# Graph attention: row maxima taken in two halves of 512 sources, and filler matmuls in three other waits

**Profiler page.** How to read it: one execution, slowest core, us unless ns; L and a number is a source line. 1 busy time by engine, 2 the same in 40 slices (tenths; PEclk the granted TensorE clock), 3 DMA queues, 4 the chain that set the end, 5 groups by cost and what they waited for, 6 DMA issues and landing times.

```text
span 323.0 us, 4719 instructions; the slowest of 8 cores (315.3 to 323.0 us)
## 1 busy us (share of the span) xinstructions
PE 301.1 (93%) x1630; PEld 123.6 (38%) x1636; DVE 220.0 (68%) x593; ACT 175.3 (54%) x306; POOL 50.6 (16%) x43
## 2 busy tenths in 40 slices
PE   8499899998899899999999999999999999989994
PEld 3244344344342111222222222221835567445674
DVE  2963756437578765888888897960657957778762
ACT  1404515243555322878888887876116785167770
POOL 4603947912200100000000000000060001100000
PEclk9979999999799755999999999999999999999999
DMA  6998016060004100000000000010000000000010
GB/s 171 319 316 226 39 30 230 0 132 3 1 0 121 29 0 1 2 2 3 0 5 0 2 1 3 17 25 11 0 2 0 0 2 1 0 0 2 0 36 32
DMA packets 5861, 14.23 MB, mean 44 GB/s; under 512 B 1087, under 2 KB 2370, under 8 KB 5838
## 3 DMA queue, kind: packets, MB, share of 16 engines
q1 hardware_dynamic: 5838, 13.93, 15.0%
HBM read 10.73 MB, written 0.52 MB: 35 GB/s over the span
## 4 chain that ended last, share of the span: by engine, by line
PE 66%; DVE 16%; issue 7%; ACT 4%; DMA 4%; SPq 1%; POOL 1%; DVEq 0%
PE banks L1052 9%; PE banks L1150 9%; PE banks L1381 7%; PE banks L1122 7%; PE banks L979 6%; PE banks L934 3%; PE banks L968 3%; DMA q_rows<-maxrow 3%; DVE h_parts L559 2%; PE banks L1288 2%; PE banks L1129 2%; DVE work L670 2%; PE banks L1291 2%; DVE xn L466 2%; PE banks L989 2%
## 5 line engine op out<-in xcount | busy, mean ns | idle before, releaser
L851 ACT ACTIVATE work<-banks,shrink 128x512 f32<-128x512 f32 x128 | 79.1, 687 | 35.6 <-PE banks L1129 35.3
L559 DVE CUSTOM_DVE_ANT_0 h_parts<-banks,noedge 128x512 bf16<-128x512 f32 x128 | 81.7, 688 | 19.8 <-PE banks L1052 18.3
L1052 PE MATMUL banks<-k_rows,q_rows 48*128 48x512 f16 x128 | 45.4, 415 | 2.3 <-DVE rowmax L559 2.1
L1129 PE MATMUL banks<-q_rows,k_rows 50*128 50x512 f16 x128 | 43.5, 400 | 0.0
L1150 PE MATMUL banks<-work,vp 128*32 128x512 f32 x256 | 40.9, 626 | 0.4 <-ACT work L851 0.4
L357 POOL TENSOR_TENSOR rstd<-var,minus_half 128x4 f32<-128x4 f32 x8 | 8.0, 1016 | 173.8 <-DVE var L460 173.8
L1381 PE MATMUL banks<-wh,work 128*128 128x129 f32 x256 | 35.0, 285 | 0.0
L382 POOL TENSOR_SCALAR noedge_t<-stage 128x1024 bf16<-128x1024 int32 x8 | 29.5, 3684 | 22.7 <-DMA stage<-in_adj_t 22.2
L1381 PEld LDWEIGHTS banks<-wh,work 128*128 128x128 f32 x256 | 30.4, 191 | 5.3 <-issue 3.6
L670 DVE SCALAR_TENSOR_TENSOR work<-banks,fcol,work 128x512 f32<-128x512 f32 x32 | 23.3, 748 | 10.3 <-PE banks L1288 10.3
L1122 PE MATMUL banks<-noedge_t,identb_s 64*64 64x512 bf16 x128 | 27.9, 432 | 0.3
(11 more groups left out here) (191 smaller groups left out, 382.4 us busy)
## 6 DMA issues: line engine op xcount, KB each, us to landing
stage<-in_adj SPq DMA_DIRECT2D x8, 512.0 KB, 12.2
stage<-in_adj_t SPq DMA_DIRECT2D x8, 512.0 KB, 6.9
crossed<-noedge_t SPq DMA_DIRECT2D x2, 512.0 KB, 6.0
late_s<-in_late_pack SPq DMA_DIRECT2D x1, 995.5 KB, 17.1
gru_s<-in_gru_pack SPq DMA_DIRECT2D x1, 643.0 KB, 7.6
q_rows<-qp SPq DMA_DIRECT2D x6, 96.0 KB, 3.3
k_rows<-kp SPq DMA_DIRECT2D x6, 96.0 KB, 3.4
xs<-in_x SPq DMA_DIRECT2D x1, 512.0 KB, 4.4
```

The source lines that it names most:

```text
L559: v.tensor_tensor_reduce(junk[:, n % 2, 0:HALF], psum[:, bank, :], noedge[:, t, halves[h]], 1.0, LOWEST, ALU.add, ALU.max, rowmax[:, h, hp ...
L851: a.activation(work[:, n % PROBS, :], psum[:, score_at(n), :], ACT.Exp, scale=shrink[:]).then_inc(S["prob_ready"], 1)
L1052: return mm(psum[:, slot_bank(slot_at[use]), :], q_rows[rows, hp, t * P:(t + 1) * P], k_rows[rows, hp, halves[h]], start=True, stop=True)
L1129: mm(psum[:, score_at(n), :], k_rows[rows, hp, kt * P:(kt + 1) * P], q_rows[rows, hp, halves[half]], start=False, stop=True, skip_group_ch ...
```

**Starting point.**

- time, median of 3 runs: 325.43 us (323.94 to 325.97)
- the profiled execution's own time: 324.58 us
- its span on the slowest core, core 2: 323.0 us
- spans of cores 0 to 7: 315.8, 317.7, 323.0, 320.9, 316.4, 316.3, 315.3, 316.6 us
- mean granted TensorE clock of cores 0 to 7: 0.981, 0.981, 0.958, 0.957, 0.987, 0.980, 0.987, 0.984
- busy share of core 2: PE, DVE, ACT, POOL: 93%, 68%, 54%, 16%
- row maxima of graph attention (L644), 128x1024: x16, 19.0 us busy, mean 1219 ns
- row maxima of the attention stage (L559), 128x512: x128, 81.7 us busy, mean 688 ns
- fillers of `keep_warm` (L934) on edge masks: x76, 18.4 us busy, mean 387 ns

**Reference program.**

```python
Wh = h @ W                                   # (1024, 128)
f1, f2 = Wh @ a[:128], Wh @ a[128:]
e = leaky_relu(f1[:, None] + f2[None, :], 0.2)
scores = where(adj > 0, e, -9e15)
h_prime = softmax(scores, axis=-1) @ Wh      # a row's maximum is over its neighbours
# layer one (L2_gnn): x = x + elu(h_prime * mask);  layer two (L3_gnn): x = x + relu(h_prime)
```

**Modification.**

- The maximum of a tile in graph attention is taken in two instructions of 512 sources each (`half_maximum`), into `mf2h`, and a small maximum over both joins them at the head of `maxima`.
- Layer one takes four first halves as soon as the first `f2` bank is there. Layer two takes two of its first halves inside the normalisation of its second half, behind the variance, and three more behind it. The waits on `rowmax_done` count halves now.
- `keep_warm` is called in three more places: 13 matmuls before the wait for the folded weights, 7 before the transposes of the attention stage, and 2 before each of the last three row products ahead of the scores. The 6 before the scores become 3.

```diff
--- before.py
+++ after.py
@@ -45,9 +45,12 @@
 
 TOP_AT = 5
 
+
+FIRSTS = (TH, TH + 1)
+
 NORM_FIRST = 3
 
-WARM_START, WARM_TOPS, WARM_SCORES, WARM_NORM, WARM_HALF = 21, 8, 6, 20, 10
+WARM_START, WARM_FOLD, WARM_QKV, WARM_TOPS, WARM_AHEAD, WARM_SCORES, WARM_NORM, WARM_HALF = 21, 13, 7, 8, 2, 3, 20, 10
 WARM_MAXIMA, WARM_ROWS = (7, 5), 4
 
 WEXT = D + 3
@@ -154,7 +157,7 @@
         junk = h_parts[:, :, :].bitcast(BF16)
         wh = sb("wh", [P, T, OW])
         fcol = sb("fcol", [P, T, 3])
-        mf2 = sb("mf2", [P, T]); gx = sb("gx", [P, T]); gm = sb("gm", [P, T])
+        mf2h = sb("mf2h", [P, 2, T]); mf2 = sb("mf2", [P, T]); gx = sb("gx", [P, T]); gm = sb("gm", [P, T])
         rinv = sb("rinv", [P, T])
         psum = ctx.enter_context(nc.psum_tensor("banks", [P, 8, HALF], F32))
 
@@ -636,20 +639,33 @@
             link(v.tensor_tensor(xs[:, :, :], xs[:, :, :], bo_s[:, None, :].to_broadcast([P, T, D]), ALU.add))
             last_contexts()
             normalise(0, 1, summed=True)
+            half_maxima = [0]
+
+            def half_maximum(t, h):
+
+
+                n = half_maxima[0]
+                half_maxima[0] += 1
+                if n >= 2:
+                    dve.wait_ge(S["rowmax_done"], n - 1)
+                v.tensor_tensor_reduce(junk[:, n % 2, 0:HALF], psum[:, f2_bank[h], :], noedge[:, t, halves[h]], 1.0, LOW_F2,
+                                       ALU.add, ALU.max, mf2h[:, h, t:t + 1]).then_inc(S["rowmax_done"], 1)
+
             for k in range(2):
 
                 def row_maxima(t):
 
 
-                    v.tensor_tensor_reduce(junk[:, t % 2, :], two_banks(f2_bank[0]), noedge[:, t, :], 1.0, LOW_F2,
-                                           ALU.add, ALU.max, mf2[:, t:t + 1]).then_inc(S["rowmax_done"], 1)
+                    for h in range(2):
+                        half_maximum(t, h)
 
                 def maxima(half):
 
 
                     c = slice(half * TH, (half + 1) * TH)
                     part = [top_parts[:, c, p] for p in range(PARTS)]
-                    dve.wait_ge(S["rowmax_done"], k * T + (half + 1) * TH)
+                    dve.wait_ge(S["rowmax_done"], 2 * T * k + (FIRSTS[k] + TH, 2 * T)[half])
+                    link(v.tensor_tensor(mf2[:, c], mf2h[:, 0, c], mf2h[:, 1, c], ALU.max))
                     dve.wait_ge(S["fcol_saved"], WH_BANKS * (k + 1))
                     v.tensor_scalar(gm[:, c], mf2[:, c], SLOPE, None, ALU.mult).then_inc(S["small"], 1)
                     link(v.scalar_tensor_tensor(out=gx[:, c], in0=mf2[:, c], scalar=1.0 - SLOPE, in1=fcol[:, c, 0],
@@ -708,23 +724,22 @@
                         v.scalar_tensor_tensor(out=result[:, halves[half]], in0=gup[:, half, :], scalar=0.0, in1=x_h,
                                                op0=ALU.max, op1=ALU.add).then_inc(S["result_ready"], 1)
 
+                if k == 0:
+                    dve.wait_ge(S["f2_ready"], 1)
+                    for t in range(FIRSTS[0]):
+                        half_maximum(t, 0)
                 dve.wait_ge(S["f2_ready"], 2 * (k + 1))
                 for t in range(TH):
-                    if t >= 2:
-                        dve.wait_ge(S["rowmax_done"], k * T + t - 1)
-                    row_maxima(t)
+                    half_maximum(t, 1)
                 maxima(0)
-                for t in range(TH, TH + 1):
-                    dve.wait_ge(S["rowmax_done"], k * T + t - 1)
-                    row_maxima(t)
+                for h in range(FIRSTS[k] - TH, 2):
+                    half_maximum(TH, h)
                 first_half = epilogue_steps(0)
                 for u in range(STEPS):
                     exponent(u)
                     if u in (0, 2, 3):
 
-                        t = TH + 1 + (0, 2, 3).index(u)
-                        dve.wait_ge(S["rowmax_done"], k * T + t - 1)
-                        row_maxima(t)
+                        row_maxima(TH + 1 + (0, 2, 3).index(u))
                     elif u == 4:
                         maxima(1)
                     elif u == T + 4:
@@ -741,7 +756,16 @@
                 for _ in zip_longest(next_norm, epilogue_steps(1)):
                     pass
                 if k == 0:
-                    normalise(1)
+                    last_norm = normalise_steps(1)
+                    for _ in range(NORM_FIRST):
+                        next(last_norm)
+                    dve.wait_ge(S["f2_ready"], 3)
+                    for t in range(2):
+                        half_maximum(t, 0)
+                    for _ in last_norm:
+                        pass
+                    for t in range(2, FIRSTS[1]):
+                        half_maximum(t, 0)
 
         @block.scalar
         def _(act):
@@ -993,6 +1017,7 @@
             for l in range(LAYERS):
                 if l == 0:
 
+                    keep_warm(WARM_FOLD, 2, qp[:, 0, :])
                     pe.wait_ge(wfold_ready, LAYERS)
                     for h in range(2):
                         pe.wait_ge(S["hT_ready"], h + 1)
@@ -1036,6 +1061,7 @@
 
             pe.wait_ge(S["sumsq_saved"], 1)
             lone_rows(1)
+            keep_warm(WARM_QKV, 2)
             turn_out(1)
             def slots_free(n):
 
@@ -1227,8 +1253,11 @@
             keep_warm(WARM_TOPS, LATER_ROWS)
             next_rows(1)
             value_sums()
-            next_rows(AHEAD)
+            next_rows(ROW_BANKS)
             pe.wait_ge(S["vsum_saved"], 1)
+            for _ in range(AHEAD - ROW_BANKS):
+                keep_warm(WARM_AHEAD, 7)
+                next_rows(1)
             keep_warm(WARM_SCORES, 7)
             todo = step_uses[:last_max] + [("turn",)] + step_uses[last_max:]
             for step in range(UNIT_STEPS):
@@ -1334,7 +1363,7 @@
                     if u >= T + 4:
                         pe.wait_ge(S["arg_ready"], k * STEPS + u - 3)
                     elif u >= T + 2:
-                        pe.wait_ge(S["rowmax_done"], (k + 1) * T)
+                        pe.wait_ge(S["rowmax_done"], 2 * (k + 1) * T)
                     elif u >= 2:
                         pe.wait_ge(S["arg_ready"], k * STEPS + u - 1)
                     b = score_bank(u)
@@ -1362,7 +1391,7 @@
 
 
                 keep_warm(WARM_MAXIMA[0], score_bank(0))
-                pe.wait_ge(S["rowmax_done"], k * T + TH)
+                pe.wait_ge(S["rowmax_done"], 2 * k * T + FIRSTS[k] + TH)
                 keep_warm(WARM_MAXIMA[1], score_bank(0))
                 top_rows(0)
                 for u in range(2):
```

**Predicted.** The prediction took the slowest core to end the kernel, with TensorE, busy 93% of the span, bounding most stages. For core 2, 1.7 + 1 + 5, some 7 us at best, less 2 us, gave 319.8 us, range 315.5 to 324.8.

**After the run.** New time over old: 0.9683, so faster.

The kernel after took 315.11 us, the median of four executions (314.77 to 316.47), against 324.98 us before (323.94 to 325.97): a ratio of 0.9683, with a 95% interval of 0.9632 to 0.9733. The profiled execution took 314.77 us, with 313.3 us as the span of its slowest core, core 0; the eight spans lie between 311.2 and 313.3 us.

The account below looks back on a forecast made before the run.

Parts of the forecast that it names:

- fillers around the last row products: Six new fillers in the short waits around 106 us remove the long slow stretch of cores 2 and 3; 5 us.
- the 2 us taken off for falls that stay: Taken off the summed gain because the clock may still fall on some core in some execution; 2 us.
- Fillers before the gates: Thirteen fillers in TensorE's 3.88 us wait before the gates at 16.0 us hold the clock, sparing core 2 about 1.7 us.
- Fillers before the attention setup: Seven fillers in the 1.59 us wait before the transposes at 83.7 us hold the clock, sparing core 2 about 1 us.
- The row maxima in halves: Splitting graph attention's row maxima on VectorE costs more per row but starts sooner; the sum over both layers is about zero.
- the later rows: In layer one the sooner start of the maxima gains nothing, and the later rows add about 0.3 us.
- the 0.4 forecast: In layer two halves end about 2 us sooner; column copies and TensorE's fillers before the top rows leave perhaps 0.4 us.
- The cause that was named: Each clock fall stands behind TensorE waits; fillers in those waits hold the clock, the third group removing the long slow stretch.

**Why the prediction was right on the direction and too small in size.**

**The main cause.** Before, on some cores TensorE's clock fell to 1.2 GHz just as the scores of the attention started, and stayed there for some 20 us, though TensorE had no idle time; busy time by stretch, core 2 before:

```profile
108.00:130.00 22.00, 22.00 (x77) 3.74 (x75) 13.12 (x43) 6.29 (x10) 0.00 (x0) 0.53 0.00 0
```

The stage then took 117.3 us instead of 110.6. Counted by a core's mean granted clock under 0.97 (it was 0.958 and 0.957 on the two cores that show the stretch in the profile), it came in 93 of 280 core executions, and since the slowest of eight cores is the metric, in 33 of 35 executions of the program. With the change it is gone, 0 of 32, and core 2, which had it in the profile, gains 6.7 us in that stage. The fillers among the last row products do this by themselves: added alone to the kernel before, with three instead of six fillers behind them, they brought 325.44 us to 318.63, with 0 of 32. In the profiled executions the slowest core without such a stretch went from 317.7 to 313.3 us, most of it by the two earlier groups of fillers, and the slowest with it ran 323.0. So of the 9.9 us some 5.3 (323.0 less 317.7) are the long stretch, and some 4.4 the rest.

**The time** was forecast at 319.8 us, from 315.5 to 324.8; it came to 315.11, below that range. The direction and the kind of cause were right. Two terms of the sum failed in size: what the fillers around the last row products give (5 us forecast, 7.1 measured), and the 2 us taken off for falls that stay, of which nothing came. They make 4.1 of the 4.7 us between forecast and result. Term by term, for core 2:

- Fillers before the gates: forecast 1.7 us, measured 1.70. With them alone undone the kernel took 317.87 us, 2.8 more, since other cores lose more there than core 2 (up to 3 us).
- Fillers before the attention setup: forecast about 1 us, measured 1.14 on core 2. With them alone undone the kernel took 315.90 us, 0.8 more.
- Fillers around the last row products: forecast 5 us, measured 7.1 (6.69 in the scores, 0.39 ahead of them). This is the term that was mis-sized. I took it as most of the difference between cores 2 and 4 at the end, 6.6 us. But core 2 was 0.73 us ahead of core 4 at the first row product (91.38 against 92.11 us), so the stretch had cost it over 7 us. Compared stage by stage the two cores give that.
- A deduction of 2 us for clocks that fall all the same: nothing of it came. No core of the kernel after had the long stretch. The short falls that stay (core 4 had one in the profile and took 111.8 us for the scores instead of 110.6) cost about 1 us. And 1.7, 1 and 5 are 7.7, not "some 7"; the 319.8 follows from 7.7 less 2.
- The row maxima in halves: forecast about zero, measured 0.17 us of gain. In layer one nothing is gained, as forecast, and the later rows cost 0.08 us and not 0.3: back to back, two halves take 1.22 us of VectorE where one whole maximum takes 1.14. In layer two VectorE is ready 1.13 us before the column copy, and TensorE's twelve fillers leave 0.33 us, near the 0.4 forecast.
- A further 0.6 us came ahead of the first projection, where the sum had nothing. Of it 0.11 us are the transposes of the setup, which no longer run partly at half clock; the other 0.52 is within what cores of one profile differ by, and no cause is shown for it.

**The cause that was named** was only partly right. The prediction had each group mend its own fall, and only the last group, around the row products, the long stretch. Alone on the kernel before, that group removed it (318.63 us, 0 of 32). But with that group undone in the kernel after, and six fillers before the scores again, the time was 316.75 us and 1 of 32 core executions had it. The setup fillers alone on the kernel before did nearly as well (319.27 us, 1 of 32); the gate fillers alone did not (322.85 us, 24 of 72). One by one on the kernel before, the groups around the row products, in the setup and before the gates gained 6.8, 6.9 and 3.3 us, 17 us together, where all of them gain 9.9: the first two remove the same stretch.

**Filled waits are not needed to be rid of the long stretch.** Nine fillers in one piece behind the unfilled waits, on the kernel before, removed it too (0 of 80; 321.01 against 326.18 us), and three instead of six brought it back in the kernel before with the setup fillers (10 of 32, against 1 with six; 322.55 against 319.27 us). With the nine, three cores of the profile still fell just ahead of the scores, for 3.4 us each. With the waits filled no core did, in the profiles of the kernel after and of the kernel before with these fillers alone; one fell 4.8 us into the scores.

The Trainium skill, TensorE: Matmul & The Clock Gate, in the section on the HAM clock gate, has the clock throttled by default and released by activity, and a table of two levels, 1.2 and 2.4 GHz. This case's traces agree on the levels, each stretch of the clock's record in the profiled executions being at 1.0 or 0.5. They agree only in part on the release: core 2 before was busy for 8.00 of 8.00 us in 112 to 120 us and stayed at 0.50.

**What stays open.** Why the setup fillers, 20 us earlier, make long falls rare was not shown. Nor was what brings the clock back after 17 to 20.5 us of scores on one core and after 3.4 us on another. The profiles do show that it goes with when the clock falls. With six or nine fillers before the scores, the three falls that began 0.98 to 1.15 us ahead of the first mask product were long, and the fourteen that began 1.22 to 3.56 us ahead of it were short; with three fillers, the three that began 1.15 to 2.33 us ahead were all long. With the setup fillers alone added, the five falls there began 2.4 us ahead or more; in the kernel before, three began 0.98 to 1.22 us ahead. That is a pattern in ten profiles, with no run made to test it.

**What to carry to other kernels.**

With several cores and the slowest one as the metric, read the granted clock core by core and price a fall on the core that has it, stage by stage against an undisturbed core, not by the spans at the end. Try fillers where, as here, a stage of small or partial products follows a row of short waits: in the waits if they fit there, or else behind them, and count over tens of core executions what they do, since one profile shows a chance event on two cores of eight. Changes that remove the same event don't add up; undo each in the full kernel as well as trying it alone.

**What the runs showed of the hardware.**

- Waits of 0.58, 0.22 and 0.22 us within two microseconds, and no longer one near, came just ahead of a fall to 1.2 GHz (core 3, with the row product fillers undone: the product at 103.29 us took 0.60 us, not 0.39). The Trainium skill, TensorE: Matmul & The Clock Gate, section on a second HAM failure mode, tells of a clock that oscillates through frequent micro-idles between groups of matmuls. The falls behind short waits here agree.
- A core whose TensorE is busy without a gap can stay at half clock: 20.5 us on cores 2 and 3 before (22.00 of 22.00 us busy at a mean of 0.53 on core 2), 17 to 20.5 us on three cores of the kernel before with setup fillers and three before the scores.
- Falls come in a few lengths: all those of the profiled executions lasted 3.4, 6.8, 17.1 or 20.5 us, by the record of the clock, apart from those at a program's end.
- A row maximum over 512 sources takes 684 ns of VectorE and one over 1024 takes 1219, but back to back they start every 0.61 and 1.14 us. So splitting costs 0.08 us a row and not the 0.15 that the durations suggest.
